# Exponentials by head on ScalarE, value products in column tiles, 32x32 block transposes, and the last ternary pass on ScalarE

## The chip, the cores and the metric

The program runs on all 8 cores of one Trainium2 chip. Each core computes 4 of the 32 sequences on its own, and the cores don't talk to each other. The metric is the device time in microseconds (us) of the slowest core. Each core has a matrix engine (TensorE, in the profile PE, its weight loads PEld), VectorE (DVE), ScalarE (ACT), GpSimd (POOL) and a queue that issues the DMAs (SP).

## What is computed

A post-norm decoder of four layers over `x` (32 sequences x 128 tokens x 128 features), all in float32. Every layer has an attention, a cross attention over a context of 77 tokens, and a feed-forward part; after each part `x = layernorm(x + part(x))`. Cut to the parts that the change touches:

```python
# L0_xattn (16 heads of 8) and L2_xattn (the same, with an additive bias fside[b, h, t, s])
attn = softmax(q @ k.T / sqrt(8) + bias); out = (attn @ v) @ Wp + bp
# L1_attn: 16 heads of 64, layernorm first, causal window of 32 tokens, ternary weights:
scale = clip(mean(abs(w), axis=1), 1e-5); w_eff = clip(round(w / scale), -1, 1) * scale
out = (softmax(q @ k.T / 8 + window mask) @ v) @ out_w_eff.T
# L1_xattn: 16 heads of 64 over the context, then @ w_out + b_out, times tanh(gate)
# L3_attn: the same shapes without softmax (linear attention); not changed in its computation
# L3_xattn, two times, 8 heads of 16: A = softmax(K).T @ V; Bm = softmax(Q) @ A  (b, h, s, e)
Bm = Bm.reshape(b, s, h * e)      # rows of one head fill whole output rows: token 16*h + a holds
y = Bm @ Wo.T                     # head h's tokens 8*a .. 8*a+7 side by side
```

## The kernel before

**Stages.** The twelve parts are stages that follow one another: l0a, l0x, l0f, l1a, l1x, l1f, l2a, l2x, l2f, l3a, l3x, l3f (layer, then a for attention, x for cross attention, f for feed-forward). Tiles and semaphores bear the stage's name, as in `l0x_e`. `x` stays on the core. In l0x, l1a, l1x, l2x and l3a two *lanes* run: lane 0 does sequences 0 and 2, lane 1 does 1 and 3, each lane with four PSUM banks of its own; in l3x all four sequences run side by side.

**Order.** Each lane of a stage is, for each engine, a Python generator that yields between its steps. The table `ORDER` at the top of the file says, engine by engine, which generator takes its next step; so the order of the instructions on every engine is written out by hand, across lanes and stages. The last step of each generator is a drain (line 270). When all engines' drains of a stage are through, SP clears its semaphores and issues the weight loads of the stage that takes its place in memory (lines 2355 to 2361). The loads of l2f (3 MB) wait in this way for l2a's drains.

**Cross attention with small heads (l0x, l2x; `small_head_attention`).** Per sequence: a product with spread keys gives the scores of 16 heads in three chunks of 6, 6 and 4 heads (line 599). VectorE finds the maximum of each row (735) and subtracts it (737), ScalarE takes one exponential per chunk (699), TensorE transposes the heads (612), ScalarE copies them (706), and 16 products of 128x128 sum into one bank (628). There each head has a full 128 columns of weights that hold its 8 value columns and zeros, in `v` (96 x 2176 per lane, set to zero by GpSimd at line 545).

**Attention with wide heads (l1a, l1x, l3a; `wide_head_attention`).** Projections (1104, 1114, 1124), scores (1134, or 1145 with two row tiles of 64 rows), maximum (1341), subtraction (1343), exponentials by chunk (1261), transposes (1163), copies (1267), then per head a product with the transposed weights as the stationary operand and 65 columns of `v` moving, of which the last gives the sum of the row (1175). VectorE divides by that sum (1359), TensorE transposes the result (1183), ScalarE copies it (1276), and the output product follows (1193).

**The factor attention (l3x; `FactorHeads`).** `pe_heads` (1930) multiplies the factor with the turned queries, ScalarE copies the result to `bT` (1957), `spread_heads` (1999) multiplies it with a mask into `lt` (128 x 1024), on GpSimd for sequences 0 and 2 and on VectorE for 1 and 3, and the output is eight products of 128x128 (1936). Both attentions of the stage do so, hence eight times in all.

**Ternary weights (`ternary_weights`).** On VectorE: row sums (1461), scales, multiply and round (1475), clamp both sides (1479, 1480), then subtract the rounding constant and multiply by the scale, 25 instructions (1486). Then TensorE transposes them and ScalarE copies them (1550), in time for l1a.

## Time and profile before

| | |
|---|---|
| times of three runs | 521.49, 547.68 and 576.79 us; median 547.68 us |
| the profiled execution | 522.89 us, of which 521.1 us are the span on the slowest core |
| spans of the eight cores | 514.9 to 521.1 us |
| busy: PE, PEld, DVE, ACT, POOL | 430.8, 360.0, 376.1, 193.3, 115.4 us |

The profile shows the slowest core. A busy PE overlaps itself, since its matmuls are pipelined, so its rate is read from how many matmuls of one line fit a stretch. A float32 product appears as two MATMUL records, a transpose as one. In the chain of waits "issue" is time that no recorded wait explains.

### The profile page before, as it was taken

How to read it: one execution, taken by the hardware profiler on the slowest of the kernel's cores; microseconds unless marked ns; L12 is line 12 of the kernel's file. 1: busy time of each engine (PE TensorE's matmuls, PEld its weight loads, DVE VectorE, ACT ScalarE, POOL GpSimd, SP SyncE). 2: the span in 40 equal slices, each digit the busy share in tenths (PEclk: the TensorE clock that was granted, in tenths of full speed). 3: DMA queues.
4: the chain of work that ended last, by engine and by line, in shares of the span. 5: the costliest groups of instructions: out<-in, count | busy, mean ns of one | idle time of the engine just before them, and what ended most of it. 6: DMA issues, size and time to landing. Idle time of an engine off the chain costs nothing.

```text
span 521.1 us, 8454 instructions; the slowest of 8 cores (514.9 to 521.1 us)
## 1 busy us (share of the span) xinstructions
PE 430.8 (83%) x3000; PEld 360.0 (69%) x3000; DVE 376.1 (72%) x1140; ACT 193.3 (37%) x440; POOL 115.4 (22%) x139
## 2 busy tenths in 40 slices
PE   4369978999999999996459799799999997678742
PEld 2137776778989889895247587688888986657402
DVE  4899888757557564788984798374665566996897
ACT  2215346354655454562232354542212214221331
POOL 6044111010054402022544222000000012222211
PEclk9999999999999999989665899899999999996855
DMA  7600040000030000200430004204000040000000
GB/s 194 205 0 1 1 92 1 0 3 1 1 137 26 3 0 1 77 1 1 135 100 1 2 0 141 103 1 163 1 2 0 19 137 2 1 1 0 2 0 21
DMA packets 10128, 20.55 MB, mean 39 GB/s; under 512 B 2502, under 2 KB 6278, under 8 KB 9574
## 3 DMA queue, kind: packets, MB, share of 16 engines
q1 hardware_dynamic: 10086, 20.01, 12.4%
q8 instruction: 24, 0.39, 0.3%
q14 instruction: 18, 0.15, 0.1%
HBM read 19.75 MB, written 0.26 MB: 38 GB/s over the span
## 4 chain that ended last, share of the span: by engine, by line
PE 57%; DVE 16%; issue 12%; DMA 5%; ACT 4%; POOL 2%; SPq 2%; PEld 1%; POOLq 1%; PEldq 1%; DVEq 1%; ACTq 0%
PE bank L1175 8%; PE bank L1104 4%; PE bank L1114 4%; PE bank L1124 4%; PE bank L1193 4%; PE bank L1145 3%; PE bank L1163 3%; DMA l2f_w_l2f_w<-in_l2f_w 2%; PE bank L599 2%; PE bank L862 2%; DMA w_l1a_out<-in_l1a_out 2%; PE bank L850 2%; PE bank L628 2%; PE bank L851 2%; PE bank L1936 2%
## 5 line engine op out<-in xcount | busy, mean ns | idle before, releaser
L944 DVE TENSOR_TENSOR l2f_h<-l2f_sg,bank 128x256 f32<-128x256 f32 x32 | 12.9, 419 | 17.4 <-ACT l2f_sg L895 17.2
L1936 PE MATMUL bank<-l3x_w_l3x_wo,l3x_lt 128*128 128x128 f32 x128 | 19.3, 314 | 3.2 <-POOL l3x_lt L1999 3.0
L895 ACT ACTIVATE l2f_sg<-bank 128x256 f32<-128x256 f32 x32 | 11.6, 383 | 26.3 <-PE bank L851 26.2
L1936 PEld LDWEIGHTS bank<-l3x_w_l3x_wo,l3x_lt 128*128 128x128 f32 x128 | 18.3, 227 | 3.8 <-POOL l3x_lt L1999 3.4
L850 PE MATMUL bank<-l2f_xT,l2f_w_l2f_w 128*128 128x256 f32 x64 | 20.2, 399 | 0.0
L862 PEld LDWEIGHTS bank<-l2f_w_l2f_w,l2f_h 128*128 128x128 f32 x128 | 17.6, 191 | 2.9 <-issue 1.1
L851 PE MATMUL bank<-l2f_xT,l2f_w_l2f_w 128*128 128x256 f32 x64 | 19.5, 388 | 0.0
L862 PE MATMUL bank<-l2f_w_l2f_w,l2f_h 128*128 128x128 f32 x128 | 18.6, 278 | 0.6 <-issue 0.3
L1347 DVE TENSOR_TENSOR l3a_w<-bank,w_const 128x512 f32<-128x512 f32 x16 | 10.2, 685 | 10.1 <-PE bank L1145 9.8
L628 PE MATMUL bank<-l0x_eT,l0x_v 96*128 96x128 f32 x128 | 16.2, 275 | 0.0
L628 PE MATMUL bank<-l2x_eT,l2x_v 96*128 96x128 f32 x128 | 16.1, 275 | 0.0
L1261 ACT ACTIVATE l1a_e<-l1a_e 128x512 f32<-128x512 f32 x16 | 9.9, 629 | 16.1 <-DVE l1a_e L1343 16.1
L628 PEld LDWEIGHTS bank<-l0x_eT,l0x_v 96*128 96x128 f32 x128 | 15.3, 192 | 0.0
L628 PEld LDWEIGHTS bank<-l2x_eT,l2x_v 96*128 96x128 f32 x128 | 15.2, 192 | 0.0
L1175 PEld LDWEIGHTS bank<-l1a_v,l1a_w 128*128 128x128 f32 x128 | 14.7, 192 | 0.5 <-issue 0.5
L1175 PE MATMUL bank<-l3a_v,l3a_w 128*128 128x65 f32 x128 | 14.9, 275 | 0.1
L1593 POOL TENSOR_TENSOR l3a_n_rstd<-l3a_n_ve,w_const 128x1 f32<-128x1 f32 x4 | 2.2, 562 | 57.1 <-DVE l3a_n_ve L1577 57.1
L1593 POOL TENSOR_TENSOR l1x_n_rstd<-l1x_n_ve,w_const 128x1 f32<-128x1 f32 x8 | 4.9, 618 | 44.9 <-DVE l1x_n_ve L1577 44.9
L1175 PE MATMUL bank<-l1x_v,l1x_w 96*128 96x65 f32 x128 | 14.9, 274 | 0.0
L1175 PEld LDWEIGHTS bank<-l3a_v,l3a_w 128*128 128x128 f32 x128 | 14.6, 192 | 0.3 <-issue 0.3
L1175 PE MATMUL bank<-l1a_v,l1a_w 128*128 128x65 f32 x128 | 14.8, 274 | 0.0
L1323 DVE COPY l1x_v<-bank 77x512 f32<-77x512 f32 x8 | 5.5, 687 | 12.8 <-PE bank L1124 12.8
(529 smaller groups left out, 1301.8 us busy)
## 6 DMA issues: line engine op xcount, KB each, us to landing
l2x_fb<-in_fside SPq DMA_DIRECT2D x4, 616.0 KB, 7.8
l2f_w_l2f_w<-in_l2f_w SPq DMA_DIRECT2D x1, 2048.0 KB, 10.2
w_l1a_qkv<-in_l1a_qkv SPq DMA_DIRECT2D x1, 1536.0 KB, 9.0
l1x_w_l1x_wkv<-in_l1x_wkv SPq DMA_DIRECT2D x1, 1024.0 KB, 5.3
l2f_w_l2f_w<-in_l2f_w SPq DMA_DIRECT2D x1, 1024.0 KB, 12.2
l3x_w_l3x_wo<-in_l3x_wo SPq DMA_DIRECT2D x2, 512.0 KB, 4.3
l1f_w_l1f_wide<-in_l1f_wide SPq DMA_DIRECT2D x1, 960.0 KB, 4.7
w_l1a_out<-in_l1a_out SPq DMA_DIRECT2D x1, 512.0 KB, 11.4
```

Source lines behind the costliest of these rows:

```text
L628: last = pe.matmul(bank[p][PV][:, 0:T], v[:, p, h * D:(h + 1) * D], eT[:, p, h, :], start=(h == 0), stop=(h == HEADS - 1))
L850: pe.matmul(pg(c, p)[0:m, :], wg, res.xT[:, p, :], start=True, stop=True)
L851: pe.matmul(pu(c, p)[0:m, :], wu, res.xT[:, p, :], start=True, stop=True).then_inc(hidden_done[p], 1)
L862: last = pe.matmul(ybank(y, p)[:, b * D:(b + 1) * D], h[:, p, c % buffers, b * T:(b + 1) * T], w, start=(k == 0 and b == 0), stop=(k == le ...
L1104: last = pe.matmul(bank[p][Q[half]][:, (c % 4) * T:(c % 4 + 1) * T], wq[:, c * 128:(c + 1) * 128], xT[:, p, :], start=True, stop=True)
L1114: last = pe.matmul(bank[p][KB[half]][:, (c % 4) * K:(c % 4 + 1) * K], wk[:, c * 128:(c + 1) * 128], src, start=True, stop=True)
L1124: pe.matmul(bank[p][V[half]][0:K, :], src, wv[:, half * 512:(half + 1) * 512], start=True, stop=True).then_inc(v_done, 1)
L1145: last[a] = pe.matmul(bank[p][2 * half + a][:, at * K:(at + 1) * K], whole[rows, p, f, :], padded[rows, p, f, :], start=(at == 0), stop=(k ...
L1163: last = pe.transpose(bank[p][EB[c]][0:K, j * T:(j + 1) * T], e[:, p, 4 * c + j, :], core.ident)
L1175: last = pe.matmul(bank[p][OB[c]][:, (h - h0) * (HD + 1):(h - h0 + 1) * (HD + 1)], w[:, p, place[h], :], v[:, p, h, :], start=True, stop=True)
L1193: last = pe.matmul(bank[p][Y][:, 0:D], oT[:, c, :], wo[:, c, :], start=(c == 0), stop=(c == 7 and not bias_row))
L1936: last = pe.matmul(self.area(t, 0), self.lt[:, t, r * T:(r + 1) * T], self.wo[:, r, :], start=(r == 0), stop=(r == self.R - 1))
```

## The change

- l0x, l1a, l1x, l2x: VectorE's subtraction is gone. The maximum is written negated, and ScalarE takes one exponential per head, with that maximum as its bias, straight from the scores' bank (in l2x from `e`, where the bias was added). 16 activations in place of 3 or 4, per sequence.
- l0x, l2x: a head's weights are 32 columns (`TILE`), and its product goes to 32 of the bank's partitions: four column tiles of which each sums four heads. `v` shrinks to 96 x 640.
- l1a, l1x: the product is turned round. `v` of a head (64 columns) is stationary, the transposed weights move (128 columns), and even and odd heads go to two column tiles of 64. The result is already transposed. The row sums come from a reduction on VectorE; their reciprocals are spread by GpSimd (`spread`), transposed by TensorE (8 transposes, where 8 transposes of the result fall away), copied by ScalarE, and VectorE multiplies (`normalize_turned`).
- l3x: the turned queries are stationary with 32 columns per group, and 8 x 32 columns of the factor move: two products of 256 columns per attention (`wide`). VectorE turns 32x32 blocks (`dve_turn_blocks`, two transposes of 128x256), and the output is two products in place of eight. `bT`, `lt` and `spread_heads` are gone, and Wo shrinks from 512 KB to 128 KB.
- Ternary weights: VectorE clamps above and subtracts; ScalarE does the lower clamp as a Relu of two instructions and multiplies by the scale in 25 Identity activations, with two operands per row.
- `ORDER` is written anew for every engine. On TensorE the last step of l2a stands after some 13 steps of l2x, where before it stood near l2x's end.

```diff
-                dve.tensor_reduce(top[:, p, h0:h1], src, AX.X, ALU.max).then_inc(top_ready, 1)
-                dve.wait_ge(top_ready, count(u, 3, c))
-                dve.tensor_tensor(e[:, p, h0:h1, :], src, top[:, p, h0:h1].unsqueeze(2).to_broadcast([P, h1 - h0, S2]),
-                                  ALU.subtract).then_inc(shifted, 1)
+                dve.tensor_reduce(top[:, p, h0:h1], src, AX.X, ALU.max, negate=True).then_inc(top_ready, 1)
...
-                act.activation(e[:, p, h0:h1, :], e[:, p, h0:h1, :], ACT.Exp).then_inc(exped, 1)
+                for h in range(h0, h1):
+                    src = e[:, p, h, :] if biased else bank[p][SCORE_BANK[c]][:, (h - h0) * S2:(h - h0 + 1) * S2]
+                    last = act.activation(e[:, p, h, :], src, ACT.Exp, bias=top[:, p, h:h + 1])
+                last.then_inc(exped, 1)
...
-                for h in range(4 * c, 4 * c + 4):
-                    last = pe.matmul(bank[p][PV][:, 0:T], v[:, p, h * D:(h + 1) * D], eT[:, p, h, :],
-                                     start=(h == 0), stop=(h == HEADS - 1))
+                for i in range(4):
+                    at = (4 * i + c) * (TILE + hd) - c * hd
+                    last = pe.matmul(bank[p][PV][TILE * i:TILE * (i + 1), 0:T], v[:, p, at:at + TILE], eT[:, p, 4 * c + i, :],
+                                     start=(c == 0), stop=(c == 3))
...
+                for h in range(8 * half, 8 * half + 8):
+                    rows, at = slice(HD * (h % 2), HD * (h % 2) + HD), h % 8 // 2
+                    last = pe.matmul(bank[p][PV[half]][rows, at * T:(at + 1) * T], v[:, p, h, :], w[:, p, place[h], :],
+                                     start=True, stop=True)
...
+        def normalize_turned(t):
+            dve.wait_ge(exped, count(t, NC, NC - 1))
+            dve.tensor_reduce(sums[:, p, :], e[:, p], AX.X, ALU.add).then_inc(summed, 1)
+            dve.wait_ge(summed, count(t))
+            dve.reciprocal(rinv[:, p, :], sums[:, p, :]).then_inc(inverted, 1)
+            for half in range(2):
+                yield
+                dve.wait_ge(rT_ready, count(t, 2, half))
+                dve.wait_ge(o_done, count(t, 2, half))
+                heads = oT[:, p, 4 * half:4 * half + 4, :].rearrange("p c t -> p (c t)")
+                dve.tensor_tensor(heads, bank[p][PV[half]][:, :], heads, ALU.mult).then_inc(oT_ready, 1)
...
-        pe.matmul(self.area(t, 3), self.am[:, t, :], self.qT[:, t, :], start=True, stop=True).then_inc(self.b_done, 1)
+        for u in range(2):
+            last = pe.matmul(self.wide(t, u), self.qT[:, t, 4 * u:4 * u + 4, :].rearrange("p r a -> p (r a)"),
+                             self.am[:, t, :, :].rearrange("p h d -> p (h d)"), start=True, stop=True)
+        last.then_inc(self.b_done, 1)
...
-        for r in range(self.R):
-            last = pe.matmul(self.area(t, 0), self.lt[:, t, r * T:(r + 1) * T], self.wo[:, r, :],
-                             start=(r == 0), stop=(r == self.R - 1))
+        for u in range(2):
+            last = pe.matmul(self.area(t, 0), self.rows[:, t, u, 0, :], self.wo[:, u, :],
+                             start=(u == 0), stop=(u == 1))
...
+    def dve_turn_blocks(self, dve, t):
+        dve.wait_ge(self.b_done, t + 1)
+        for u in range(2):
+            last = dve.transpose(self.rows[:, t, u, :, :].rearrange("p x (h a) -> p h x a", h=self.H), self.wide(t, u))
+        last.then_inc(self.rows_ready, 1)
...
+        act.activation(w_qkv[:, :, :], w_qkv[:, :, :], ACT.Relu, bias=core.ones_sq[:, 0:1])
+        act.activation(w_out[:, :], w_out[:, :], ACT.Relu, bias=core.ones_sq[:, 0:1]).then_inc(lifted, 1)
...
+            last = act.activation(w, w, ACT.Identity, scale=row_scale[:, j:j + 1], bias=row_less[:, j:j + 1])
```

## Rows read from the trace of the kernel before

**Rows 1.** Busy time in seven stretches: us, then PE, PEld, DVE, ACT, POOL, clock, DMA.

```profile
31.00:78.00 47.00, 42.00 (x272) 32.90 (x273) 41.23 (x117) 19.31 (x48) 12.70 (x15) 1.00 0.12 26
78.00:107.00 29.00, 24.29 (x148) 18.85 (x148) 23.70 (x94) 14.63 (x26) 3.77 (x6) 1.00 0.00 1
107.00:176.00 69.00, 68.06 (x585) 59.47 (x585) 44.65 (x110) 34.15 (x66) 17.68 (x21) 1.00 0.09 32
176.00:240.00 64.00, 62.64 (x481) 56.75 (x482) 41.61 (x113) 33.98 (x70) 13.12 (x15) 0.97 0.05 17
286.00:318.00 32.00, 28.39 (x171) 21.43 (x171) 27.50 (x61) 13.21 (x34) 7.93 (x9) 0.93 0.00 1
318.00:331.00 13.00, 10.17 (x87) 9.48 (x85) 7.68 (x21) 4.90 (x13) 2.39 (x5) 1.00 0.70 244
431.00:486.00 55.00, 42.12 (x268) 35.50 (x266) 43.73 (x153) 16.59 (x59) 14.75 (x13) 0.88 0.01 1
```

**Rows 2.** The chain that ended last, in l1a and l3a: start, us, what.

```profile
115.44 1.09 PE bank L1145 x16
...
123.94 3.58 PE bank L1175 x32
...
385.38 1.99 PE bank L1145 x32
```

**Rows 3.** The same chain, from 286 to 400 us: l2x and the start of l2f.

```profile
299.27 1.79 PE bank L628 x16
...
315.92 1.17 PEldq L270
...
318.12 12.15 DMA l2f_w_l2f_w<-in_l2f_w
...
336.08 0.43 PE bank L850 x2
```

**Rows 4.** TensorE's instructions in order of time, at l2f's start.

```profile
330.36 0.41 PE L315 MATMUL bank<-w_ident,w_x 128*128 128x128 f32 x2 [2.46 <-DMA l2f_w_l2f_w<-in_l2f_w]
```

**Rows 5.** The chain again, between l1f and l2a.

```profile
253.35 1.85 POOL l2x_v L545
```

**Rows 6.** The chain from 426 to 521.1 us: its shares by line, then pieces in l3x.

```profile
by line: issue 27.2%; PE bank L1936 9.7%; POOL l3x_lt L1999 5.2%; PE bank L1913 4.6%; DVE l3x_lt L1999 4.1%; PE bank L1175 3.8%; POOLq L270 3.3%; DVE l3x_y L1588 2.7%; PE bank L1930 2.5%; DVE l3x_s L1582 2.1%; PE bank L1193 2.1%; DVE l3x_to
...
468.81 3.78 PE bank L1936 x16
...
474.46 3.43 PE bank L1936 x16
...
479.72 2.00 DVE l3x_lt L1999
```

**Rows 7.** Groups by line and shape: busy us, mean ns | idle before.

```profile
L944 DVE TENSOR_TENSOR l2f_h<-l2f_sg,bank 128x256 f32<-128x256 f32 x32 | 12.9, 419 | 17.4 <-ACT l2f_sg L895 17.2
...
L1343 DVE TENSOR_TENSOR l1a_e<-bank,l1a_top 128x512 f32<-128x512 f32 x16 | 11.1, 692 | 0.6
...
L743 DVE TENSOR_REDUCE l0x_sums<-l0x_e 128x16 f32<-128x1232 f32 x4 | 5.7, 1430 | 0.2
...
L737 DVE TENSOR_TENSOR l0x_e<-bank,l0x_top 128x462 f32<-128x462 f32 x8 | 5.1, 639 | 0.3
...
L1486 DVE TENSOR_SCALAR w_l1a_qkv<-w_l1a_qkv,row_scale 128x128 f32<-128x128 f32 x24 | 5.0, 279 | 0.1
...
L1359 DVE TENSOR_TENSOR l1a_o<-bank,l1a_rinv 128x448 f32<-128x448 f32 x8 | 5.0, 624 | 0.3
```

**Rows 8.** ScalarE instructions with a bias, or scale and bias, per row: min/median/max ns.

```profile
L680 ACT ACTIVATE l0x_kT<-bank,w_cols x4: 308/324/327, 17.9 to 47.6; 128x77 f32<-128x77 f32 x4
...
L1228 ACT ACTIVATE l1a_xT<-bank,w_cols x4: 453/460/463, 107.5 to 149.2; 128x128 f32<-128x128 f32 x4
```

**Rows 9.** ScalarE in order of time, in l0x: one copy alone, four in a row.

```profile
61.04 0.59 ACT L706 ACTIVATE l0x_eT<-bank 77x512 f32<-77x512 f32 x1 [0.75 <-PE bank L612]
...
70.12 2.13 ACT L706 ACTIVATE l0x_eT<-bank 77x512 f32<-77x512 f32 x4 [0.75 <-PE bank L612]
```

More of the change, by code:

```diff
@@ L1300, in _ @@
             yield
-            turned_heads(t)
+            if soft:
+                yield from turned_sums(t)
+            else:
+                turned_heads(t)
             if exists(t + LANES):
```

362 lines of the change are left out of this document (202 added, 160 removed).

## The prediction

> **What bounds the kernel now.** I first read the busy time by stretch, to see which engine each stage is short of [rows 1]. In l1a and l1x TensorE works 68.1 of 69 us and 62.6 of 64: these stages last as long as TensorE's list of products. In l0x TensorE (42.0 of 47) and VectorE (41.2) share the blame. In l3x both are at 42 to 44 of 55 and neither is full, which points to a chain of dependent steps. Second, the chain of waits, for what a product costs when TensorE is the bound. The value products of l1a run 32 records in 3.58 us, 0.112 us each; the scores, in two row tiles, run 16 records in 1.09 and 32 in 1.99 us, which is 0.056 us a record and 0.19 us a group [rows 2]. The value products of l2x run at 0.112 us too [rows 3]. Third, the joint between l2x and l2f: the chain passes through TensorE's drain at 315.92 and then a load of 12.15 us [rows 3], and TensorE sits idle 2.46 us for it [rows 4]. Fourth, l3x: of the last 95.1 us of the chain the output products hold 9.7%, the spread on GpSimd 5.2% and on VectorE 4.1%, together 18.1 us [rows 6].
>
> The sum is made against the profiled execution: 522.9 us, 521.1 of span and 1.8 around it. It lies 24.8 us under the median of the three runs and 1.4 above the lowest; the forecast is for an execution of that kind.
>
> **Value products in l1a and l1x: -11.2 us.** Per sequence 32 records in two groups of 16, each in two column tiles. Priced like the row tiles, 2 x 1.09 = 2.18 us for 3.58: -1.4, times 8 sequences. No row shows a column tile, so the ends are 0 (no overlap, the moving 128 columns set the pace) and 32 x 0.056 = 1.79 us, -14.3 in all; I take the row tiles as nearest. The transposes stay 8 for 8 and so do ScalarE's copies. All this is on TensorE, the bound, if nothing else comes up to it:
> - ScalarE: an instruction of 128x77 with a bias per row takes 0.324 us [rows 8]; in a row they overlap by 0.08, as four copies of 0.59 take 2.13 [rows 9]. So 0.24 us a head in l1x and about 0.29 for 128 columns: 3.9 and 4.6 us a sequence, some 2.2 more than the chunked exponentials. ScalarE then has 34.2/4 + 2.2 = 10.7 us a sequence, TensorE 68.1/4 - 1.4 = 15.6.
> - VectorE in l1a: -4 x 0.69 for the subtractions, -1.5 for dividing (two of 0.62 and a short one), +2.3 for the sums (1.43 us per 1232 columns, here 2048), +1.4 for two products of 512 columns at 0.69, +0.2 for a reciprocal [rows 7]: 11.2 becomes 10.8.
> - The new wait: the reciprocals' transposes follow the last exponential by the sums (2.3), the reciprocal and two copies on GpSimd (128x512 each; a memset writes 2176 columns in 1.85 us [rows 5], so from 0.44 us, and I allow 1.2), about 5 us. Queued behind them on TensorE are this lane's output and the other lane's steps. The lane's own transposes, its first half of products and the other lane's projections cover it. Without that cover it costs up to 2.5 us a sequence.
> - The softmax chain gets no longer: after its maximum a chunk of four heads waits 4 x 0.29 = 1.16 us, where it waited 0.69 for the subtraction [rows 7] and about 0.6 for the exponential, by the copies of that size [rows 9].
>
> The Trainium skill, in "TensorE: Matmul & The Clock Gate", section "The mechanism" of its part on packing, speaks against this: a weight load overlaps running matmuls only if its row group is another one. Column tiles share all rows. Here full-width loads do overlap (0.112 us for a load and a matmul of 65 columns), so I keep the row tiles' price; what the rule would give is a rival below.
>
> **l2x and the start of l2f: -8.1 us.** Four groups of 8 records per sequence. At the pair's price 4 x (8 x 0.056 + 0.19) = 2.55 us for 3.58; with four tiles at once 4 x (8 x 0.028 + 0.19) = 1.66. I take the middle, -1.4, since four tiles should beat two, yet nothing here runs below 0.056. Four sequences give -5.6. The other 2.5 us come from the rewritten order: l2a's last step on TensorE moves from near l2x's end to its beginning, so SP issues the 12 us load some 15 us sooner and the wait [rows 4] goes. Next in line is l2x's own list on TensorE. Ends: -2.5 (no tile gain) and -10.2. Exponentials add 2.2 us a sequence to ScalarE, which had 13.2 of 32 us.
>
> **l0x: -3 us.** TensorE saves 5.6 as above. VectorE loses 7.0 (462 columns in 0.64, so 1.75 for the 1232 of a sequence) and 5.6 of ternary work [rows 7]: 41.2 becomes 28.6. But ScalarE gains 9.2 of exponentials and the ternary passes: 24 instructions with two operands per row at 0.46 - 0.08 [rows 8], 9.1 us, plus 1.2 for the wide one and 3.7 for Relus over 4096 columns, priced by the copies [rows 9]: 14 us. The new order puts six ternary steps inside l0x, so ScalarE has 19.3 + 9.2 + 14 = 42.5 us in a stage that lasts 47. VectorE was relieved of 5.6 us by giving ScalarE 14. So most of TensorE's gain is withheld. Ends: -9, if l0f's idle ScalarE (14.6 of 29) takes the excess, and +5, if the first ternary step of 3.7 us stands ahead of copies that TensorE waits for.
>
> **l3x: -6 us.** Of the 18.1 us on the chain, 9.2 are output products, which is five groups of 1.8 us. Each becomes two calls (4 records at 0.112, 0.45 us), the wide products (4 records of 256 columns at 0.43 per two [rows 3], 0.86 us) and two transposes. No row shows a block transpose; I price it as VectorE's product of 128x256, 0.42 [rows 7]. That is 2.2 us, five times 11, so -7. Copying `bT` goes as well. But VectorE is the next bound: it gives up four spreads of 2.0 us [rows 6] and takes 16 transposes of 0.42, 8.0 for 6.7, where GpSimd had carried half. So I take -6. Ends: -10, with transposes at 0.28, and 0, with transposes at 0.84, which puts 5.4 us net on VectorE.
>
> **Between l1f and l2a: -1.3 us.** The memset on the chain [rows 5] writes 640 columns in place of 2176: 0.54 for 1.85 us. The smaller load of Wo is hidden, as it is under way long before l3x.
>
> Sum: 11.2 + 8.1 + 3 + 6 + 1.3 = 29.6; 522.9 - 29.6 = 493.3 us.
>
> **The rivals.**
> - *Column tiles don't overlap.* Value products stay at 3.58 us. Then 11.2, 5.6 and about 2 in l0x are lost: 512 us. For: no row shows one. Against: the row tiles run at half the price. 0.10.
> - *Loads wait for running matmuls.* A record then costs its moving 128 columns (0.108, as 256 take 0.215 [rows 3]) plus its load (128 columns in at most 0.112 [rows 2], so 0.056 for 64 and 0.028 for 32). l1a and l1x: 32 x 0.164 = 5.2 us a sequence, 3.1 above my 2.18, over 8 sequences 24.6; l2x 32 x 0.136 = 4.35, 2.2 above mine, 8.8; l0x about 4. Time 531 us. That is what the Trainium skill's section cited above would come to. 0.05.
> - *VectorE bounds l3x,* the gain there stays at 0: 499 us. For: 43.7 busy of 55. Against: 18 us of other work on the chain. 0.17.
> - *More than forecast:* small tiles at 0.028, l0x free of ScalarE, l3x -10: 483 us. 0.13.
> - *Slower: ScalarE in order.* The exponentials of one lane stand in ScalarE's queue ahead of the copies that TensorE's other lane needs. The price is the exposed part of 16 x 2.2 + 14 = 49 us in l0x, l1a, l1x and l2x. All of it exposed gives 542; it decides against me by 2% when 40 us are, which is 2.2 us of TensorE waiting for ScalarE per sequence and the passes too. For: l0x, where ScalarE is at 42.5 of 47. Against: 10.7 us of 15.6 in l1a. 0.05. For the moved pass, the Trainium skill ("ScalarE: Activation LUTs", section "Rules for kernel authors") says to keep relu and mul on VectorE; the trace agrees in the price, 0.46 against 0.28 us [rows 7, 8], and its time would be that of the +5 end, 501 us.
> - *The forecast:* 0.50, by itself 486 to 501 us.
>
> **How the numbers follow.** Likeliest 493.3. Leaving out the slower cases and the better half of the best one, the range is 480 to 514. A measurement here tells about 2%, 10.5 us. Below 512.4 lie the forecast, l3x at 0, the better case and half of the first rival: 0.85. Within 2% the other half and the load rule: 0.10. Slower 0.05.
>
> **What would show it.** Value products of l1a in 16 records per 1.1 us, in l2x 8 per 0.4 to 0.65; TensorE full in l1a and l1x, which last 63 and 58 us; no idle ahead of l2f, which starts 8 us earlier relative to l2x; ScalarE at 40 us or more in l0x; block transposes near 0.42 us. I am wrong if TensorE waits for ScalarE or for the spread reciprocals for over 1 us a sequence, or if a column tile takes 0.112 us a record.

## The result and the profile after

The changed kernel takes 507.6 us in the median of 4 runs (506.8 to 524.2) where the kernel before took 535.0 beside it (521.5 to 576.8, 4 runs). Some executions of either kernel are several per cent longer at a lower granted clock (the 524.2 and the 576.8 here), so ratios are made of the others alone. The ratio of the two is 0.972, 95% interval 0.970 to 0.974; in a later session, six runs against ten, it was 0.967 (0.962 to 0.971). So the change brings about 3%. I had forecast 5.7%: the direction and the range hold, the size is half.

The profiled execution took 507.7 us, its slowest core 506.0 of span, against 522.9 and 521.1: 15 us where the sum said 29.6. To see where, I took from both traces the moment at which a stage writes its last sequence (the last instruction on VectorE that writes `w_x` for it), as the median of the eight cores, and the differences of these moments:

| stretch | before, us | after, us | difference | forecast |
|---|---|---|---|---|
| l0a to l0f | 111.2 | 113.1 | +1.9 | -3 |
| l1a and l1x | 137.6 | 133.0 | -4.6 | -11.2 |
| l1f, l2a, l2x | 82.1 | 77.6 | -4.5 | -1.3 and most of -8.1 |
| l2f | 48.0 | 49.5 | +1.5 | the rest of -8.1 |
| l3a | 59.6 | 58.9 | -0.7 | 0 |
| l3x | 61.9 | 51.1 | -10.8 | -6 |
| l3f | 17.1 | 17.3 | +0.2 | 0 |

The sum is -17.0 for a median core. The eight cores don't run in step, so a difference of medians is not quite a length. Below, "a stage lasted" means its own length on each core, and of these the median. By that measure l1a and l1x together changed by -3.7 us (136.8 to 133.1), l2f by +2.3 (47.3 to 49.6) and l3x by -11.3 (62.4 to 51.1); l0f went from 29.2 to 33.7, l0x from 45.3 to 45.9, l0a from 36.2 to 33.7, l2x from 40.2 to 33.2 and l2a from 15.4 to 19.4 (the new order interleaves these two more).

First the busy time by stretch in the trace after, on core 7, its slowest; the columns are those of [rows 1], which are of core 0.

```profile
33.00:79.00 46.00, 34.74 (x258) 21.97 (x256) 33.66 (x89) 38.94 (x122) 10.86 (x13) 0.84 0.09 27
78.00:90.00 12.00, 10.50 (x37) 8.76 (x38) 5.56 (x31) 5.77 (x9) 0.55 (x1) 0.50 0.00 1
114.90:180.10 65.20, 62.76 (x577) 50.07 (x575) 38.91 (x77) 41.95 (x114) 22.18 (x27) 1.00 0.09 33
180.10:247.90 67.80, 59.02 (x508) 49.39 (x506) 47.64 (x123) 43.25 (x125) 18.79 (x26) 1.00 0.05 16
326.70:336.70 10.00, 10.00 (x48) 8.75 (x48) 3.98 (x22) 7.67 (x13) 0.15 (x1) 0.79 0.56 212
435.20:486.30 51.10, 30.21 (x159) 21.31 (x158) 45.96 (x194) 14.41 (x51) 8.87 (x16) 0.85 0.00 1
```

The stretches are l0x, the joint of l0x and l0f, and then, from end to end on this core, l1a, l1x, the first 10 us of l2f, and l3x. Two numbers weren't in my sum at all: the granted clock of TensorE is 0.50 from 78 to 90 us and 0.79 in the first 10 us of l2f. The same before, on core 7, without l0x and l3x:

```profile
78.00:90.00 12.00, 9.55 (x58) 7.29 (x58) 10.69 (x50) 8.57 (x13) 1.23 (x2) 1.00 0.01 1
110.90:178.30 67.40, 66.22 (x573) 57.80 (x573) 42.58 (x101) 33.63 (x65) 16.92 (x21) 1.00 0.09 32
178.30:247.70 69.40, 63.20 (x502) 56.62 (x500) 48.70 (x137) 35.23 (x72) 16.22 (x19) 0.99 0.05 15
328.80:338.80 10.00, 9.71 (x59) 8.28 (x59) 5.89 (x30) 8.26 (x14) 0.00 (x0) 1.00 0.01 2
```

From 78 to 90 us TensorE got through 37 instructions at the clock of 0.50, and through 58 at 1.00. Core 7 flatters the comparison: in the first 10 us of l0f the clock of the eight cores was 0.50 to 1.00 before (median 0.90) and 0.50 to 0.70 after (median 0.50). Core 3 of the kernel before had the low clock too:

```profile
80.00:90.00 10.00, 9.47 (x37) 8.24 (x37) 8.19 (x36) 5.24 (x10) 0.00 (x0) 0.50 0.01 2
```

Its l0f lasted 32.5 us, where it lasted 29.1 on cores 0 and 7 with the clock at 1.00 throughout: 3.4 us in one and the same kernel. The change made usual what had befallen one core.

The instructions in order of time show the joint of l0x and l0f line by line; TensorE on core 7, after:

```profile
74.57 0.79 PE L627 MATMUL bank<-l0x_eT,l0x_v 96*32 96x128 f32 x16
77.10 0.80 PE L648 MATMUL bank<-l0x_w_l0x_wp,l0x_oT 128*128 128x128 f32 x2 [1.74 <-DVE l0x_oT L751]
...
80.44 1.20 PE L849 MATMUL bank<-l0f_xT,l0f_w_l0f_wg 128*128 128x256 f32 x2
```

and the same joint before:

```profile
73.43 1.95 PE L628 MATMUL bank<-l0x_eT,l0x_v 96*128 96x128 f32 x16
76.19 0.49 PE L649 MATMUL bank<-l0x_w_l0x_wp,l0x_oT 128*128 128x128 f32 x2 [0.81 <-DVE l0x_oT L752]
...
77.92 0.68 PE L850 MATMUL bank<-l0f_xT,l0f_w_l0f_wg 128*128 128x256 f32 x2
```

The value products of the last sequence went from 1.95 to 0.79 us, as wished. But the wait behind them grew from 0.81 to 1.74 us, and the same two matmuls of 256 columns then take 1.20 in place of 0.68. The clock was at the lower of its two levels (1.2 of 2.4 GHz) after a stage in which TensorE was busy 35.1 of 46.3 us on this core, where it had been 39.8 of 45.6. The share alone doesn't foretell the level: before, in the 20 us ahead of 80 us, TensorE was busy 15.9 us on core 0, which kept 1.00, and 16.3 on core 3, which fell.

The prices of the forecast, as measured: the value products of l1a, the transposes of its exponentials, the exponentials, the sums and the block transposes of l3x (busy us, mean ns; idle before):

```profile
L1193 PE MATMUL bank<-l1a_w,l1a_v 128*64 128x128 f32 x128 | 8.8, 279 | 0.0
L1183 PE MATMUL bank<-w_ident,l1a_e 128*128 128x128 f32 x64 | 9.3, 279 | 0.4
L1311 ACT ACTIVATE l1a_e<-bank,l1a_top 128x128 f32<-128x128 f32 x64 | 17.2, 409 | 4.8 <-DVE l1a_top L1406 4.8
L1414 DVE TENSOR_REDUCE l1a_sums<-l1a_e 128x16 f32<-128x2048 f32 x4 | 9.1, 2285 | 5.8 <-ACT l1a_e L1311 5.8
L2079 DVE STREAM_TRANSPOSE l3x_rows<-bank 128x256 f32<-128x256 f32 x16 | 6.2, 424 | 0.3
```

8.8 us for four sequences is 2.2 a sequence; I had 2.18. Before it was 14.8 (L1175, 128 records). The exponentials cost 4.3 us a sequence (4.6 forecast), the sums 2.285 us (2.3), a block transpose 0.424 (0.42). In l2x and l0x 16 records in column tiles of 32, half a sequence, take 0.57 to 0.8 us, where 16 had taken 1.79 to 1.95; all four sequences take 5.7 us in l2x and 6.5 in l0x, so 1.4 and 1.6 a sequence, where I had 2.2 and 1.66 as the best case. The other prices were right, and this one too high. One account of an engine was off: from 33 to 79 us, in l0x, VectorE is busy 33.7 us where I had 28.6, of which 2.1 is one clamp (last section). The rest of the miss is what the freed time was worth.

### The profile page after: what moved, and what is told of

It reads as the page before. It is cut to its first block, busy times and chain, and to the rows that moved or that the text cites. A ratio compares the mean times of both kernels' runs of the same rounds, so it can differ in the third digit from the quotient of the medians.

```text
span 506.0 us, 8473 instructions; the slowest of 8 cores (500.3 to 506.0 us)
## 1 busy us (share of the span) xinstructions
PE 401.3 (79%) x2920; PEld 318.9 (63%) x2920; DVE 348.9 (69%) x1060; ACT 240.6 (48%) x665; POOL 111.4 (22%) x151
## 4 chain that ended last, share of the span: by engine, by line
PE 53%; DVE 19%; ACT 12%; issue 9%; DMA 2%; POOL 2%; SPq 2%; POOLq 1%; DVEq 0%; ACTq 0%
PE bank L861 5%; PE bank L1126 4%; PE bank L849 4%; PE bank L850 4%; PE bank L1136 4%; PE bank L1238 4%; PE bank L1146 4%; ACT l2x_e L700 3%; PE bank L1167 3%; PE bank L1218 3%; PE bank L610 2%; ACT w_l1a_qkv L1627 2%; PE bank L1156 2%; PE bank L597 1%; ACT l0x_e L700 1%
## 5 line engine op out<-in xcount | busy, mean ns | idle before, releaser
L943 DVE TENSOR_TENSOR l2f_h<-l2f_sg,bank 128x256 f32<-128x256 f32 x32 | 12.9, 418 | 15.7 <-ACT l2f_sg L894 15.5
L1311 ACT ACTIVATE l1a_e<-bank,l1a_top 128x128 f32<-128x128 f32 x64 | 17.2, 409 | 4.8 <-DVE l1a_top L1406 4.8
L861 PEld LDWEIGHTS bank<-l2f_w_l2f_w,l2f_h 128*128 128x128 f32 x128 | 18.1, 196 | 1.7 <-DVE l2f_h L943 0.6
L700 ACT ACTIVATE l0x_e<-bank,l0x_top 128x77 f32<-128x77 f32 x64 | 14.9, 383 | 4.7 <-DVE l0x_top L737 4.6
L700 ACT ACTIVATE l2x_e<-l2x_e,l2x_top 128x77 f32<-128x77 f32 x64 | 16.6, 354 | 0.2 <-DVE l2x_top L737 0.2
L1406 DVE TENSOR_REDUCE l1a_top<-bank 128x4 f32<-128x512 f32 x16 | 10.4, 685 | 8.1 <-PE bank L1172 8.0
L1311 ACT ACTIVATE l1x_e<-bank,l1x_top 128x77 f32<-128x77 f32 x64 | 14.9, 358 | 2.2 <-DVE l1x_top L1406 2.2
L527 POOL TENSOR_TENSOR l0x_kspread<-l0x_kT,w_const 128x1232 f32<-128x1232 f32 x4 | 9.6, 2399 | 27.3 <-ACT l0x_kT L679 27.3
L1218 PE MATMUL bank<-l3a_v,l3a_w 128*128 128x65 f32 x128 | 14.8, 274 | 0.1
L597 PE MATMUL bank<-l0x_kspread,l0x_q 128*128 128x462 f32 (+1 forms) x24 | 12.4, 605 | 2.4 <-DVE l0x_q L755 2.3
L610 PE MATMUL bank<-w_ident,l2x_e 128*77 128x128 f32 x64 | 11.4, 343 | 3.4 <-ACT l2x_e L700 3.1
L850 PEld LDWEIGHTS bank<-l2f_xT,l2f_w_l2f_w 128*128 128x128 f32 x64 | 12.7, 199 | 1.9
L1414 DVE TENSOR_REDUCE l1a_sums<-l1a_e 128x16 f32<-128x2048 f32 x4 | 9.1, 2285 | 5.8 <-ACT l1a_e L1311 5.8
```

Source lines behind the costliest of these rows:

```text
L597: last = pe.matmul(out, q[:, p, :], kspread[:, p, h0:h1, :], start=True, stop=not masked)
L610: last = pe.transpose(bank[p][c][0:S2, j * T:(j + 1) * T], e[:, p, 4 * j + c, :], core.ident)
L700: last = act.activation(e[:, p, h, :], src, ACT.Exp, bias=top[:, p, h:h + 1])
L850: pe.matmul(pu(c, p)[0:m, :], wu, res.xT[:, p, :], start=True, stop=True).then_inc(hidden_done[p], 1)
L861: last = pe.matmul(ybank(y, p)[:, b * D:(b + 1) * D], h[:, p, c % buffers, b * T:(b + 1) * T], w, start=(k == 0 and b == 0), stop=(k == le ...
L1218: last = pe.matmul(bank[p][OB[c]][:, (h - h0) * (HD + 1):(h - h0 + 1) * (HD + 1)], w[:, p, place[h], :], v[:, p, h, :], start=True, stop=True)
```

## The experiments

Each kernel is the changed one with the edit shown. Its time stands as a ratio to the kernel before, run beside it, with the 95% interval; the changed kernel itself has 0.972 and 0.967. The stages say more than the ratio: where an edit leaves them alone, l0x, l1a, l1x and l3a repeat within 0.3 us from kernel to kernel. l2x and l2f scatter by 2 us and more, with the clock: in the changed kernel l2x lasted 31.6 us on the two cores at a clock of 0.99 and 33.2 to 33.4 on the five at 0.91, and l2f 47.4 on the one core at 1.00 and 49.7 on core 7. There I lean on rows.

### Exponentials in chunks again, in the small-head stages

```
- last = act.activation(e[:, p, h, :], src, ACT.Exp, bias=top[:, p, h:h + 1])   # for each head
+ dve.tensor_tensor(e[:, p, h0:h1, :], src, top[...], ALU.subtract).then_inc(shifted, 1)
+ act.wait_ge(shifted, count(t, 3, c)); last = act.activation(e[:, p, h0:h1, :], e[:, p, h0:h1, :], ACT.Exp)
```

> The changed kernel with the exponentials of l0x and l2x alone put back to one per chunk behind VectorE's subtraction. Theory (ScalarE's queue holds the small-head stages: four groups of l2x_e stand on its chain for 14.4 us): l2x, 33.2 us from end to end of stages, falls by 2 to 4, and l0x, 45.9, by 1 to 2, so 503 to 505 us in all against 507.6. Rival (VectorE, which takes 7 us back in each stage, is as late): both stages within 1 us and 506 to 510 us. Rival (the order was written for exponentials by head): both stages longer by 1 to 3 us, 510 to 513.

Measured: 516.5 us, ratio 0.984 (0.981 to 0.988). l0x 45.9 became 52.8, l2x 33.2 became 37.8. The theory fell, and the third case came true, with a larger loss than it allowed. The chain of l2x in the changed kernel does go through ScalarE's exponentials,

```profile
298.37 4.13 ACT l2x_e L700 x16
...
306.70 3.99 ACT l2x_e L700 x16
```

but the chunked form is worse. Its waits on TensorE in l0x (total, times, longest) name VectorE:

```profile
PE bank L623 <- DVE l0x_rinv L754: 4.8, 1, 4.8
PE bank L599 <- DVE l0x_q L763: 3.5, 2, 3.2
```

The subtractions stand in VectorE's queue ahead of work that TensorE needs sooner. Part of the loss may be that the written order suits the exponentials by head; the two aren't separated here.

### The same in the wide stages

The edit is that of the run above, in `softmax` and `exponentials` of l1a and l1x.

> The changed kernel with the exponentials of l1a and l1x alone put back to one per chunk behind VectorE's subtraction. Theory (TensorE waits there for the chain of sums, reciprocal, spread and copy, not for the exponentials): l1a 65.2 and l1x 68.0 us stay within 1 us, or get longer by up to 2 since VectorE takes back 11 us; 507 to 511 us. Rival (ScalarE's 42 of 65 us stand in the way of its copies, for which TensorE waits 2.9 us in l1x): together 3 to 5 us shorter, 503 to 505.

Measured: 518.9 us, 0.988 (0.984 to 0.993). l1a lasted 73.5 us for 65.2, l1x 71.9 for 68.0. Neither case came true. The longest waits of TensorE are now

```profile
PE bank L1118 <- DVE l1a_xn L1691: 4.5, 2, 2.9
PE bank L1207 <- POOL l1x_qT L1102: 2.2, 2, 1.2
```

so VectorE's subtractions stand ahead of the norm (`l1a_xn`) that feeds the next sequence, though VectorE is busy only 49.3 of 74 us. The exponentials by head are therefore worth 12 us in these stages, with this order; how much of it the order owes isn't separated. They pay for what the transposed output added to VectorE: 9.1 us of sums in l1a alone.

### The ternary step back on VectorE

```
- act.activation(w_qkv, w_qkv, ACT.Relu, bias=1); ... act.activation(w, w, ACT.Identity, scale=row_scale, bias=row_less)
+ last = dve.tensor_scalar(w, w, -ROUND, row_scale[:, j:j + 1], ALU.add, ALU.mult)      # step 5, as before
```

> The changed kernel with the ternary weights' last step back on VectorE (clamp, then subtract and scale by row), its five steps put among VectorE's of l0x, the six of ScalarE taken out. Theory (14 us of ScalarE's passes stand on the chain of l0x, 9 of them in its last 18 us): l0x 45.9 us falls by 3 to 5, and as TensorE is then denser its granted clock, 0.50 to 0.73 at 60 to 90 us, stays nearer to 1 and l0f (33.7) falls by 1 to 3; 500 to 504 us. Rival (VectorE takes their place on the path): l0x within 1 us, 506 to 509.

Measured: 506.8 us, 0.966 (0.962 to 0.969), and in a second session 510.0 us beside 509.7 for the changed kernel:

> The kernel with the ternary weights' last step on VectorE, again. Theory (the step costs VectorE 5.6 us where ScalarE had 14, but neither holds l0x): within 1 us of the changed kernel on the same chip. Rival (ScalarE's passes held l0x's chain): 2 us or more under it.

0.967 (0.962 to 0.972), no difference. l0x 45.7 for 45.9, l0f 33.8 for 33.7. ScalarE's busy time in l0x fell from 38.9 to 26.7 of 46 us and the stage didn't notice:

```profile
33.00:79.00 46.00, 34.90 (x261) 22.05 (x259) 36.87 (x111) 26.65 (x96) 10.52 (x14) 0.83 0.12 27
```

The chain of waits from 50 to 80 us now goes through VectorE's ternary steps where it went through ScalarE's:

```profile
50.63 1.17 DVE w_l1a_qkv L1561 x6
51.80 1.35 DVE l0x_sums L742
...
62.91 2.96 DVE mean_part L1566 x5
```

The rival was right.

### Keeping TensorE's clock up at the start of l0f

```
- for j in range(4):
+ for j in [0, 1, 2, 3] * (2 if masked else 1):        # each transpose of exponentials in l0x twice
```

> The changed kernel, where TensorE writes each transpose of the exponentials in l0x twice: 64 more records, some 7 us of work with the same output. Theory (TensorE, given time, idles in l0x, its granted clock falls to 0.5, and l0f starts on slow matmuls: 0.484 us for 128x256 where it was 0.393): the clock at 60 to 90 us rises, l0f falls from 33.7 to 30 to 31, and l0x gets longer by 0 to 4; 505 to 509 us. Rival (l0f is longer because the ternary transposes moved into it): the clock may rise but l0f stays above 33, and the time is 508 to 513.

Measured: 510.2 us, 0.971 (0.967 to 0.975). The clock rose at 60 to 80 us (from 0.68 and 0.67 to 0.92 and 0.84 on core 0) but stayed at 0.50 from 80 to 90, and l0f at 33.7; l0x got 2.3 us longer. By itself this looks like the rival. But the records didn't stand where TensorE idled. The next run put them there:

```
+ for j in [0, 1, 2, 3] * (2 if masked and u >= LANES else 1):     # transposes twice, in each lane's last sequence alone
...
+ elif name in ('l0x',):            # last output product of a lane: 12 transposes into a free bank
+     for j in range(12): pe.transpose(bank[p][2][0:S2, ...], e[:, p, j, :], core.ident)
  pe.wait_ge(oT_ready, count(u))
+ for j in range(8): pe.transpose(core.bank[p][0][:, 0:T], core.x[:, p * G, :], core.ident)   # l0f
  pe.wait_ge(res.xT_ready, p + 1)
```

> The changed kernel with work added on TensorE that changes no result: in the last sequence of each lane in l0x every transpose of exponentials is written twice, 12 more are issued ahead of the last output product and 8 ahead of l0f's router in each lane, some 8 us of records at the end of l0x. Theory (TensorE is idle there for 5 us in gaps of 0.5 to 1.7, its granted clock goes to 0.5 from 80 to 90 us, and l0f's first 12 us run at half speed): the clock at 70 to 90 us rises, l0f falls from 33.7 to 30 us, l0x is longer by at most 2; 504 to 506 us. Rival (l0f is long by its order, not by the clock): l0f stays at 33.7, time 508 to 511.

Measured: 506.6 us, 0.964 (0.957 to 0.971). From 80 to 90 us, core 7:

```profile
80.00:90.00 10.00, 9.21 (x65) 7.82 (x64) 6.63 (x39) 7.52 (x11) 0.55 (x1) 1.00 0.00 1
```

l0f lasted 30.1 us in place of 33.7 (six cores; 31.6 on two), and 16 matmuls of 256 columns say why. In the changed kernel, and below in this one:

```profile
L849 PE MATMUL bank<-l0f_xT,l0f_w_l0f_wg 128*128 128x256 f32 x16 | 6.3, 484 | 0.0
```

```profile
L852 PE MATMUL bank<-l0f_xT,l0f_w_l0f_wg 128*128 128x256 f32 x16 | 4.9, 386 | 0.0
```

More work on TensorE, less time in l0f: the 3.6 us there were the clock's, as the 3.4 between cores of the kernel before say too. l0x pays 2.1 us for the records, so little is left over: at the end of l0f 0.9 us, and beside the changed kernel in one session

> The kernel with the added records at the end of l0x, again. Theory (the 3.6 us that l0f gains outweigh the 2.1 us that l0x loses, as the ends of the stages show): 1 to 2 us under the changed kernel on the same chip, a ratio between the two of 0.996 to 0.998. Rival (both are the clock's scatter): no difference.

509.4 against 509.7 us, 0.965 (0.961 to 0.970) against 0.967. No difference that can be told. This time l0f lasted 31.6 us for 33.7 (30.1 on three cores; on the other five the clock was 0.91 from 90 to 110 us) and l0x 48.2 for 45.7, so what l0f gained, 2.1 us, is less than what the records cost. The Trainium skill ("TensorE: Matmul & The Clock Gate", part "The HAM clock gate", section "What's actually happening") says that the gate sets the clock by how busy TensorE has been of late; the two runs agree.

The same in l2x and at l2f:

> As fill_tail, and the same added records in l2x and ahead of l2f's router. Theory (l2f's first 15 us, at a granted clock of 0.83 and 0.66, are slow for the same reason as l0f's): l2f 49.6 falls to 47 to 48 with l2x within 1 us, so 503 to 505 us. Rival (l2f waits for something else at its start): l2f within 0.5, l2x longer by 1 to 2, 507 to 508.

Measured: 507.7 us, 0.968 (0.964 to 0.972). The first 10 us of l2f are at the full clock, with 64 instructions for 48 on core 7:

```profile
325.70:335.70 10.00, 10.00 (x64) 9.01 (x63) 4.93 (x25) 8.07 (x14) 0.15 (x1) 1.00 0.59 211
```

and l2f lasts 48.2 us on every core, at a clock of 1.00 throughout, where it had been 47.4 to 49.8 (median 49.6). The difference of the medians is no larger than the scatter; it is the row that shows the mechanism. l2x lasts 35.3 for 33.2. Again the records cost what the clock gives back.

### Both alterations together

> The changed kernel with the two alterations that made it no slower, together: the ternary weights' last step back on VectorE, and the added records at the end of l0x and ahead of l0f's router that keep TensorE's clock up. Theory (they act on different things: the first on ScalarE's queue and the clock in l0x, the second on the clock at the joint): l0x and l0f together 77.5 us against 79.6, in all 504 to 506 us against 507.6, a ratio to the kernel before of 0.962 to 0.967. Rival (either alone raises the clock as far as it goes): as ternary_vector or fill_tail, within 0.5 us of the better.

Measured: 510.3 us, 0.967 (0.963 to 0.970); l0x 49.0, l0f 30.4.

> As both_a, without the doubled transposes in l0x: only the 12 records ahead of the last output product and the 8 ahead of l0f's router, which stand in gaps. Theory (the doubled transposes made l0x 2 us longer, and with VectorE doing the ternary step the clock stays high enough without them): l0x 46 us and l0f 30 to 31, 502 to 504 us. Rival (without the doubled transposes the clock falls at 80 us again): l0f 32 to 34, 506 to 508 us.

Measured: 509.1 us, 0.964 (0.961 to 0.966); l0x 48.5, l0f 31.2. Without the doubled transposes the clock held as well, 1.00 from 80 to 90 us on every core, so the rival was wrong of the clock; but l0x still got longer by 2.6 us, which the theory didn't have. Neither theory's gain came: the sum of l0x and l0f is 79.4 and 79.7 against 79.6. No version beat the changed kernel by more than the sessions scatter.

### What the column tiles bring, by themselves

```
- rows, at = slice(HD * (h % 2), HD * (h % 2) + HD), h % 8 // 2
+ rows, at = slice(0, HD), h % 8 // 2
```

> The changed kernel with every value product of l1a and l1x in the same column tile (rows 0 to 63 of the bank; the outputs of these stages are wrong in it): the same loads of 64 columns and the same moving columns, without a second tile beside. Theory (the tiles overlap each other, and that is the whole gain): 0.112 us a record, value products from 2.2 to 3.8 us a sequence, l1a and l1x longer by 4 to 6 us each, 516 to 519 us. Rival (the loads are shorter, and that halves the price): 0.056 us a record, no change.

Measured: 517.6 us, 0.986 (0.979 to 0.993). l1a 69.6 us for 65.2, l1x 72.5 for 68.0, 8.9 us in all.

```profile
L1193 PE MATMUL bank<-l1a_w,l1a_v 128*64 128x128 f32 x128 | 15.7, 276 | 0.0
```

128 records take 15.7 us in one tile and 8.8 in two: it is the second tile beside that halves the price, not the shorter load. Of 6.9 us that TensorE has less to do in l1a, 4.4 show in the stage.

```
- pe.matmul(bank[p][PV][TILE * i:TILE * (i + 1), 0:T], ..., start=(c == 0), stop=(c == 3))
+ pe.matmul(bank[p][PV][0:TILE, 0:T], ..., start=(c == 0 and i == 0), stop=(c == 3 and i == 3))
```

> The changed kernel with every value product of l0x and l2x in the same 32 rows of the bank (the outputs of these stages are wrong in it): the same loads and moving columns, without other tiles beside. Theory (the tiles overlap and save 10 us of TensorE's list in each stage, but only part shows): l2x longer by 3 to 5 us; l0x longer by 2 to 4 but, as TensorE idles less, l0f shorter by 1 to 3; 510 to 513 us. Rival (the small-head stages are held by ScalarE and the chain, not by TensorE): both within 1 us, 506 to 509.

Measured: 522.1 us, 0.997 (0.994 to 1.000). l0x 51.9 for 45.9, l2x 43.0 for 33.2; l0f 33.2 for 33.7 and l2f 47.4 for 49.6.

```profile
L627 PE MATMUL bank<-l0x_eT,l0x_v 96*32 96x128 f32 x128 | 18.1, 297 | 4.0 <-ACT l0x_eT L708 2.0 <-POOL l0x_v L537 2.0
```

18.1 us for the products that take 6.5 in four tiles, and 16.2 before. So the small tiles are worth more than I thought any part of this change to be: 15.8 us in l0x and l2x, less 2.7 in the stages behind, where l2f lasts 47.4 us at a clock of 1.00 on five cores. Part of that may be this kernel's own, since its products add up in the same rows. And it is their worth in the changed kernel only: without them l0x lasts 6.6 us and l2x 2.7 longer than in the kernel before (45.3 and 40.3). So something else in the change costs these stages as much. The rewritten order is the nearest candidate, and no run tests it.

### The chain of reciprocals in l1a and l1x

```
- pool.wait_ge(inverted, count(t));              of = rinv[:, p, 8 * k:8 * k + 8]
+ pool.wait_ge(scores_done, count(t, NC, NC-1)); of = core.ones_sq[:, 0:8]
```

> The changed kernel, where GpSimd's two copies in l1a and l1x spread a constant and wait for the scores alone, so that TensorE's transposes no longer wait for sums and reciprocal (the outputs of these stages stay unnormalised). Theory (of 12.4 us that the column tiles took off TensorE's list, the chain of sums, reciprocal, spread, copy and product gave back 5 to 6 as idle TensorE): l1x 68.0 falls by 3 to 4, l1a 65.2 by 1 to 1.5; 502 to 504 us. Rival (the idle time is that of the copies behind the transposes and of the order): both within 1 us, 506 to 508.

Measured: 507.6 us, 0.967 (0.962 to 0.973). l1a 64.4 for 65.2, l1x 67.8 for 68.0. Neither the theory's 3 to 4 us in l1x nor its total: TensorE doesn't lose its gain by waiting for reciprocals. The sums themselves made shorter:

```
- dve.tensor_reduce(sums[:, p, :], e[:, p], AX.X, ALU.add)
+ dve.tensor_reduce(sums[:, p, :], e[:, p, :, 0:K:4], AX.X, ALU.add)
```

> The changed kernel with the sums of exponentials in l1a and l1x taken over every fourth key (the outputs of these stages are wrong in it): 1.7 us less VectorE work per sequence in l1a, 1.0 in l1x, 11 us in all, and a chain shorter by as much. Theory (the division by turned reciprocals costs TensorE's list and the joints between stages, not VectorE's time): l1a within 0.8 us, as in the kernel where the spread waits for nothing, l1x within 0.5, 506 to 508. Rival (VectorE's queue, with l1f's steps in it, sets the end of l1x): l1x shorter by 1.5 to 3 us, 504 to 506.

Measured: 508.5 us, 0.963 (0.959 to 0.966); l1a 64.0 for 65.2 and l1x 68.2 for 68.0. l1a gave 1.2 us, a little more than the theory allowed. l1x looks as if it gave nothing, but the clock differs. The last 20 us of l1x on core 7, in the kernel before, in the changed one and with the short sums:

```profile
227.70:247.70 20.00, 14.01 (x123) 12.79 (x122) 18.64 (x62) 8.25 (x17) 5.63 (x8) 0.97 0.00 1
227.90:247.90 20.00, 13.09 (x128) 10.50 (x128) 18.79 (x57) 9.17 (x19) 5.84 (x9) 1.00 0.00 1
227.00:247.00 20.00, 15.45 (x128) 12.87 (x126) 17.41 (x53) 7.82 (x15) 5.84 (x9) 0.83 0.00 1
```

Cores with the same clock in these 20 us can be compared. At 0.83 l1x lasts 68.9 us in the changed kernel (one core) and 68.2 to 68.3 with the short sums (six cores); at 0.91 it lasts 68.0 (two cores) and 66.6 to 66.7 (two cores). So the shorter sums are worth 0.7 to 1.3 us in l1x as well, and a lower clock hid it. VectorE is busy 18.8 of these 20 us and TensorE 13.1, and it was 18.6 and 14.0 before the change: the end of l1x is VectorE's more than TensorE's.

### The waits at the end of l1x

TensorE's waits in l1x, in the changed kernel (total us, times, longest):

```profile
PE bank L1205 <- ACT l1x_oT L1329: 2.9, 2, 1.8
PE bank L1238 <- DVE l1x_oT L1422: 1.6, 2, 1.1
```

These 4.5 us stand behind 226 us, in the last two sequences. ScalarE's queue shows what is ahead of the copies (L1329):

```profile
226.14 2.27 ACT L1311 ACTIVATE l1x_e<-bank,l1x_top 128x77 f32<-128x77 f32 x10
228.22 0.67 ACT L1329 ACTIVATE l1x_oT<-bank 128x512 f32<-128x512 f32 x1
228.90 1.28 ACT L1784 ACT_TABLE_LOAD   x1
230.20 0.63 ACT L1784 ACTIVATE l1f_u<-l1f_h 128x512 f32<-128x512 f32 x1
```

Ten exponentials ahead of the first, and a table load with a gelu of l1f ahead of the second. Two edits, another bank and another order:

```
+ def turned_bank(t, k): return 3 if cross and k and t < LANES else RT[k]
```

> The changed kernel, where in l1x the second half of the turned reciprocals goes to PSUM bank 3 for the first two sequences, in place of the bank that holds the first half, so that TensorE needn't wait for ScalarE to copy the first half out. Theory (2.9 us of TensorE's idle time in l1x, in two waits, is this copy): l1x shorter by 1 to 1.5 us, 506 to 507. Rival (the wait comes from ScalarE's place in its queue and falls on the product that follows): within 0.5 us.

Measured: 507.6 us, 0.967 (0.961 to 0.973), l1x 67.9. It says nothing of the waits above: bank 3 is free in the first two sequences only, and the waits are in the last two (still 2.9 us in its trace). I chose the edit without knowing at what time each wait stands.

```
  scalar: - l1x1 l1x1 l1x0 l1x0 l1f0 l1x1 l1f1 l1x0      + l1x1 l1x0 l1x0 l1x1 l1x0 l1f0 l1x1 l1f1
  vector: - l1x1 l1x0 l1f0 l1f1 l1x0                     + l1x0 l1x1 l1x0 l1f0 l1f1
```

> The changed kernel with two places of the written order changed near the end of l1x: on ScalarE the two copies of turned reciprocals of the third sequence go ahead of the fourth's last four exponentials and of the first gelu with its table load; on VectorE its two products go ahead of five steps of l1f. Theory (in the last 20 us of l1x TensorE waits 1.82 us for the first copy, which stands behind ten exponentials, and 1.05 for the second product, so the two last sequences keep nothing of the column tiles): both waits under 1 us together, l1x 68.0 falls by 1.5 to 2, 505 to 506 us. Rival (the last sequence's own chain or l1f's steps, now later, take their place): within 0.5 us.

Measured: 507.9 us, 0.970 (0.967 to 0.973), l1x 68.0, and of the waits

```profile
PE bank L1205 <- ACT l1x_oT L1329: 2.0, 2, 1.0
PE bank L1238 <- DVE l1x_oT L1422: 0.3, 1, 0.3
```

The two fell from 4.5 to 2.3 us, TensorE's wait for a copy of l1f (`l1f_aT`) rose from 0.4 to 1.6, and the stage's end stayed where it was, also between cores of the same clock (68.0 at 0.91 in both). That is the rival. It fits with VectorE at 18.8 of the last 20 us: this wait of an engine that isn't the bound cost nothing.

### What bounds l3x

```
+ dve.transpose(self.spare[:, t, u, :, :]..., self.wide(t, u))     # each block transpose once more, to an unused tile
  last = dve.transpose(self.rows[:, t, u, :, :]..., self.wide(t, u))
```

> The changed kernel with each block transpose of l3x issued twice, the first into an unused tile: 16 more of 0.424 us, some 6.5 us of VectorE. Theory (l3x is bound by VectorE, busy 42.7 of 47 us, so what VectorE was relieved of is what the stage gained): l3x 51.1 gets longer by 5 to 6.5 us, 512 to 514. Rival (a chain of dependent steps holds it, the transposes stand on it for a few groups): longer by 1 to 3 us, 508 to 511.

Measured: 517.1 us, 0.986 (0.983 to 0.990). l3x 56.9 for 51.1 and l3a 59.6 for 58.9: 5.8 us in l3x for some 6.5 of work, so VectorE is the first bound of l3x. It isn't the only one. Core 7, and core 1 of the same execution:

```profile
433.50:490.40 56.90, 32.54 (x158) 22.62 (x156) 50.65 (x207) 14.48 (x51) 8.86 (x16) 0.80 0.00 1
434.20:494.70 60.50, 36.68 (x158) 25.87 (x158) 50.94 (x208) 14.41 (x51) 8.87 (x16) 0.70 0.00 1
```

VectorE has the same work, and the stage is 3.6 us longer where TensorE's granted clock is 0.70.

### The changed kernel beside them

> The changed kernel itself, beside the two below on the same chip. The ratio to the kernel before was 0.972 at first; kernels that left every stage alone but a few waits came to 0.967 and 0.970 on other chips, so 0.967 to 0.972 here, 507 to 509 us.

Measured: 509.7 us (509.0 to 511.5), 0.967 (0.962 to 0.971): the ratio as expected, the time just above.

## Where the prediction held and where it failed

**What bounds the kernel.** Right of l1a. Of l1x it was right only up to 228 us: the stretch of [rows 1] ends at 240, and the stage lasts to 249 on core 0; in its last 20 us VectorE was at 18.6 and TensorE at 14.0. So the 58 us that I gave l1x were those of a cut stage; it lasts 67.8. Of l3x it was wrong to read "neither is full": over the whole stage VectorE was busy 50.0 of 61.5 us (core 0), and doubling its transposes showed it to be the first bound now.

**Value products in l1a and l1x, -11.2.** The failed step is "All this is on TensorE, the bound, if nothing else comes up to it". The term was right as work: 14.8 + 14.9 us of products became 8.8 + 8.5, -12.4. But on core 7, from the end of l0f to that of l1x, TensorE's busy time fell by 7.6 us only (129.4 to 121.8) and its idle time rose by 3.8 (7.4 to 11.2; 1.2 of it in l1a, 2.6 in l1x), which leaves -3.8. In the busy time, counted from the groups of both traces, two things came in. The transposes cost 2.4 us more (those of the exponentials 9.3 and 8.9 for 8.5 and 8.6, those of the reciprocals 4.6 and 5.1 where those of the result had taken 4.2 and 4.2), though I had written "8 for 8". And l1f's products took 0.8 us more of l1x. By stage time the tiles alone are worth 8.9 us (one tile in place of two) and the two stages gained 3.7, so what came with the tiles costs 5.2. Of that, the sums hold 1.2 in l1a and, between cores of like clock, 0.7 to 1.3 in l1x; the wait for reciprocals holds 0.8 at most, in l1a. My "new wait" of 2.5 us a sequence had its cover, as forecast. The other 2 to 3 us aren't settled. The clock is not the reason: it is 1.00 in l1a on every core, and in l1x 0.95 to 1.00 after and 0.97 to 1.00 before.

**l2x and the start of l2f, -8.1.** l2a and l2x together lasted 56.7 and now 52.3 us, -4.3, where the tiles were to give -5.6. The DMA wait ahead of l2f is gone, as I said. But I booked its 2.5 us as gained, and the failed step is "Next in line is l2x's own list on TensorE": in l2x TensorE is busy 26.7 of 33.4 us on core 7, and l2f lasts 2.3 us longer. Some 1 us of this is the clock, which has a median of 0.80 over the cores in the first 10 us of l2f for 0.92 before; in the changed kernel l2f lasts 47.4 us on core 5, at 1.00, and 49.7 on core 7, at 0.79. The rest is not: at 1.00 it had lasted 46.0. With 295 of TensorE's instructions for 283, more work of l2f and l3a stands in it. With the clock kept up the first 10 us held 64 instructions for 48.

**l0x, -3.** The size and the reason both missed. ScalarE was at 38.9 of 46 us (I had 42.5 of 47), and it didn't matter: 12 us of it taken away changed l0x by 0.2. "So most of TensorE's gain is withheld" is the failed step: by undoing the tiles l0x loses 6.0 us, and by undoing the exponentials by head 6.9, so both gains are in it. What takes them away again isn't shown. Candidates are the lower clock inside l0x (0.82 for 0.98 on core 7), a chain that now ends in VectorE's and ScalarE's steps, and the new order. What the sum left out without a reason is l0f: +4.5 us, of which 3.6 came back when TensorE was kept busy at the joint (2.1 in the later session).

**l3x, -6.** The mechanism held and the term was too small, though how much too small depends on the clock. The transposes cost 0.424 us, as priced. But VectorE's busy time fell by 4.0 us (50.0 on core 0 before, 46.0 after), where I had 1.3: the four spreads that it loses took 8.8 us (2.19 each), not 8.0, the 16 transposes hold it for 6.2 in all, not 6.7, and some of its short steps had been stretched by GpSimd's spreads (last section). And its idle time fell from 11.5 to 5.1, part of it as TensorE's output products ahead of it shrank (`l3x_s` had waited 4.0 us for L1936). Another part may be the clock, 0.74 to 0.83 over the cores before and 0.83 to 0.85 after. The two cores that had the same, core 3 before and core 5 after:

```profile
441.50:500.70 59.20, 41.83 (x248) 32.28 (x247) 50.80 (x181) 16.00 (x59) 18.67 (x20) 0.83 0.00 1
```

```profile
429.10:481.40 52.30, 31.06 (x159) 21.70 (x158) 45.95 (x195) 14.62 (x51) 8.87 (x16) 0.83 0.00 1
```

are 6.9 us apart, near the forecast, where the medians are 11.3 apart. No experiment separates the two. I counted chain pieces where the bound engine's own account, busy and idle, was the better sum. The rival "VectorE bounds l3x, gain 0" named the right engine and the wrong size.

**Between l1f and l2a, -1.3.** l1f lasts 25.6 for 25.4; nothing to be seen of it.

**The total.** That it lies in the range owes something to luck: l1a, l1x, l2x, l2f and l0f fell short of the forecast by more than l3x's surplus of 5 us could make up, and that surplus is in part unexplained.

**The rivals.** Column tiles overlap, so the first two fall. With the second falls, for these tiles, the sentence of the Trainium skill ("TensorE: Matmul & The Clock Gate", section "The mechanism") that a load overlaps running matmuls only in another row group: 16 records of 64 columns by 128, all on the same rows, take 1.09 us, 0.068 each with the start of the group in it. "ScalarE in order" can be seen (1.8 us behind ten exponentials in l1x) and doesn't decide. One mechanism wasn't among the rivals: the clock, with 3.6 us in l0f, some 1 in l2f and an unknown part of l3x. It doesn't explain the largest shortfall, that of l1a and l1x. The rows of the kernel before had a mark of it, 0.88 in l3x and 0.93 in l2x, where TensorE was busy for 42.1 of 55 and 28.4 of 32 us, and 1.00 in l1a, where it was full [rows 1]. But they also had 1.00 in l0x at 42.0 of 47 and in l0f at 24.3 of 29, so the busy share gave a warning and not a forecast.

## What to carry to other kernels

Work taken off TensorE is worth its price only where TensorE stays busy; where it then idles, the granted clock can fall, and the bill comes in the next stage, on other lines. So read the clock by stretch, and on every core, first, ask of each relieved stage what share of it TensorE will be busy, and compare two kernels on cores of like clock and between each core's own moments. For a stage bound by one engine, forecast that engine's busy time and its idle time, not pieces of the chain; and look up when a wait happens before making an experiment of it.
